# Swin blocks: another order of one chunk's operations on TensorE and the engines that feed it

**Profile.** The page is one execution under the profiler, slowest core; times in us unless marked ns, Lnnn a source line. Parts: engine busy times, 40 slices in busy tenths (PEclk is TensorE's granted clock), DMA queues, the critical chain, the costliest instruction groups (busy, mean ns, idle before and its releaser), DMA issues. The chain is left out here.

```text
span 6234.8 us, 106230 instructions
## 1 busy us (share of the span) xinstructions
PE 5761.4 (92%) x42656; PEld 2600.4 (42%) x42656; DVE 4267.6 (68%) x6781; ACT 3927.3 (63%) x4349; POOL 2597.6 (42%) x2260
## 2 busy tenths in 40 slices
PE   7999999999999969999999979999996999999566
PEld 2222222222222212222222226666664666666355
DVE  6666666666666639999999965666664556666477
ACT  4777777777777737677777744555553454445465
POOL 2565666656656631211212115555553444444000
PEclk9999999999999979999999988899997888888787
DMA  1110101101010021111111000000001111111243
GB/s 32 25 24 18 31 8 33 26 15 26 16 24 9 16 45 24 38 38 38 38 38 31 14 19 13 19 19 17 17 19 26 16 20 19 19 18 15 74 118 95
DMA packets 214411, 179.02 MB, mean 29 GB/s; under 512 B 175712, under 2 KB 178528, under 8 KB 204704
## 3 DMA queue, kind: packets, MB, share of 16 engines
q1 hardware_dynamic: 213920, 172.23, 12.4%
HBM read 112.78 MB, written 47.71 MB: 26 GB/s over the span
## 5 line engine op out<-in xcount | busy, mean ns | idle before, releaser
L214 POOL TENSOR_TENSOR a_sum_p<-a_sum_p,a_p 128x512 f32<-128x512 f32 x960 | 1231.4, 1283 | 733.7 <-ACT a_p L265 731.3
L265 ACT ACTIVATE a_p<-a_s_ps 128x1024 f32<-128x1024 f32 x1024 | 1042.2, 1018 | 435.7 <-PE a_s_ps L460 430.3
L714 DVE TENSOR_SCALAR_CACHE_REDUCE a_p<-a_s_ps 128x1024 f32<-128x1024 f32 x1024 | 1212.8, 1222 | 68.2 <-PE a_s_ps L778 38.7
L680 ACT ACTIVATE a_p<-a_p,a_nrow 128x4096 f32<-128x4096 f32 x256 | 949.7, 3710 | 411.8 <-DVE a_nrow L717 411.8
L473 PE MATMUL a_acc<-a_p,a_vt 128*64 128x512 f32 x4096 | 1104.5, 618 | 0.6 <-ACT a_accs L251 0.6
L790 PE MATMUL a_acc<-a_p,a_vs 128*64 128x512 f32 x4096 | 999.3, 609 | 1.1 <-ACT a_res L687 0.9
L345 DVE TENSOR_SCALAR_CACHE_REDUCE a_srow<-a_s_ps 128x1024 f32<-128x1024 f32 x512 | 626.5, 1224 | 345.8 <-PE a_s_ps L448 345.0
L355 DVE TENSOR_REDUCE a_mparts<-a_s_ps 128x1 f32<-128x1024 f32 x512 | 626.3, 1223 | 239.3 <-PE a_s_ps L448 239.3
L987 POOL TENSOR_TENSOR w_p<-w_p,w_nmx 128x1024 f32<-128x1024 f32 x256 | 486.6, 1901 | 634.2 <-DVE w_nmx L1120 634.2
L448 PE MATMUL a_s_ps<-a_ks,a_qs 96*128 96x512 f16 x2048 | 627.3, 388 | 17.7 <-DMA a_ks<-a_hb 12.9
L460 PE MATMUL a_s_ps<-a_qs,a_ks 97*128 97x512 f16 x2048 | 620.7, 385 | 2.6 <-DMA a_qs<-a_mrow 2.1
(11 more groups left out here) (167 smaller groups left out, 7582.7 us busy)
## 6 DMA issues: line engine op xcount, KB each, us to landing
bl_s<-bl_drow SPq DMA_DIRECT2D x8, 2048.0 KB, 7.5
a_xa<-x SPq DMA_DIRECT2D x8, 1024.0 KB, 7.4
a_xr<-x SPq DMA_DIRECT2D x16, 512.0 KB, 6.7
a_rden<-a_rrow SPq DMA_DIRECT2D x64, 128.0 KB, 2.9
after_attention<-a_res SPq DMA_DIRECT2D x64, 128.0 KB, 2.4
a_xa<-after_attention SPq DMA_DIRECT2D x8, 1024.0 KB, 7.6
a_xr<-after_attention SPq DMA_DIRECT2D x16, 512.0 KB, 8.5
a_qs<-a_packed SPq DMA_DIRECT2D x32, 256.0 KB, 4.5
```

Of the source, the lines that this page charges most:

```text
L214: e.tensor_tensor(sum_p[:, y], sum_p[:, y], p[:, kt % NP, CH:UQ], ALU.add).then_inc(addp_done, 1)
L265: e.activation(p[:, kt % NP], s_ps[:, slot_b(kt)].rearrange("p a n -> p (a n)"), ACT.Exp).then_inc(exp_done, 1)
L680: e.activation(p[:, s], p[:, s], ACT.Exp, bias=nrow[:, s:s + 1], accum_out=z[:, s:s + 1]).then_inc(exp_done, 1)
L714: e.tensor_scalar(p[:, s, c * PW:c * PW + PW], s_ps[:, c % 2].rearrange("p a n -> p (a n)"), 1.0, None, ALU.mult, ALU.max, accum_out=nm[:, ...
```

**Starting point.**

| what | before |
|---|---|
| median of 3 runs (lowest to highest), us | 6249.13 (6235.43 to 6255.25) |
| profiled execution: its time, us | 6236.65 |
| profiled execution: its span, us | 6234.8 |
| mean granted TensorE clock over the span | 0.931 |
| TensorE matmul busy over the span | 92% |
| VectorE, ScalarE, GpSimd busy over the span | 68%, 63%, 42% |
| first score matmuls of the Swin blocks at, us | 3736.3 |
| last score matmuls of the Swin blocks at, us | 5787.9 |

**Computes.**

```python
def _block(x, H, W, shift, mask, n1g, n1b, qw, qb, pw, pb, rpb, n2g, n2b, f1w, f1b, f2w, f2b):
    shortcut = x
    h = layernorm(x, n1g, n1b).reshape(B, H, W, Cc)
    if shift > 0:
        h = jnp.roll(h, (-shift, -shift), (1, 2))
    xw = ...                                     # windows of 8 x 8 positions
    q, k, v = (xw @ qw + qb) ...                 # 8 heads of 8 channels
    attn = jnp.einsum('bhnd,bhmd->bhnm', q * SCALE, k) + bias   # and the mask, where shifted
    attn = jax.nn.softmax(attn, axis=-1)
    o = jnp.einsum('bhnm,bhmd->bhnd', attn, v) ...
    x = shortcut + (o @ pw + pb)
    h2 = layernorm(x, n2g, n2b)
    return x + (gelu(h2 @ f1w + f1b) @ f2w + f2b)

t = layernorm(t, pe_g, pe_b)
for i, shift in enumerate((0, 4)):
    t = _block(t, 64, 64, shift, ...)
```

**Change tried.** The operations and their data stay as they are, and no buffer, semaphore or wait is added or taken away. What changes is the order in which the engines issue the parts of a step. On TensorE, the second MLP layer moves from behind the transposes of `u` = 0 to ahead of the products, the `pe` sums of squares go ahead of the products, the projection goes behind the products, the mean of the second normalisation goes behind the transposes of `u` = 1, its sums of squares move from `u` = 1 to `u` = 2, its spread goes to the end of `u` = 2, and the first MLP layer moves from the end of `u` = 2 to `u` = 3, behind `values`. GpSimd, ScalarE and VectorE follow: the row maxima come directly behind the bias, and `power(1, c)` and `variance(1, c)` move to `u` = 2.

```diff
--- before.py
+++ after.py
@@ -995,12 +995,12 @@
                     power(0, a * LA)
                 if quad(n + 1):
                     subtract(n + 1)
+                if u == 1 and a is not None:
+                    power(0, a * LA + LA - 1)
+                if u == 2 and c is not None:
+                    power(1, c)
                 if u == 2 and quad(n + 2):
                     keys(n + 2)
-                if u == 1 and a is not None:
-                    power(0, a * LA + LA - 1)
-                if u == 1 and c is not None:
-                    power(1, c)
 
         @block.scalar
         def _(e):
@@ -1054,12 +1054,10 @@
                     variance(0, a * LA)
                 if u == 1 and has_a:
                     squares(0, a * LA + LA - 1)
-                if u == 1 and has_c:
-                    squares(1, c)
                 if u == 2 and has_a:
                     scaled(0, a * LA + LA - 1, "norm1", a)
                 if u == 2 and has_c:
-                    scaled(1, c, "norm2", c)
+                    variance(1, c)
                 if u == 3 and has_c:
                     gelu(c)
                 if quad(n):
@@ -1068,14 +1066,16 @@
                     turned(c)
                 if u == 0 and has_a and LA == 2:
                     scaled(0, a * LA, "pe", a)
+                if u == 1 and has_c:
+                    squares(1, c)
                 if u == 1 and has_a:
                     variance(0, a * LA + LA - 1)
-                if u == 1 and has_c:
-                    variance(1, c)
                 if u == 3 and b is not None and LA == 2:
                     squares(0, b * LA)
                 if quad(n + 1):
                     exponentials(n + 1)
+                if u == 2 and has_c:
+                    scaled(1, c, "norm2", c)
 
         @block.vector
         def _(e):
@@ -1168,39 +1168,35 @@
                 has_a, has_c = a is not None, c is not None
                 if quad(n + 1):
                     add_bias(n + 1)
+                    maxima(n + 1)
+                if u == 0 and f is not None:
+                    finished(f)
                 if u == 0 and quad(n - 1):
                     outputs(n - 1)
+                if u == 0 and has_a and LA == 2:
+                    normal(0, a * LA)
                 if u == 1 and has_c:
                     residual(c)
-                if u == 3 and has_a:
-                    values(a, 1)
-                if quad(n + 1):
-                    maxima(n + 1)
-                if u in (1, 3) and quad(n - 1):
-                    outputs(n - 1)
                 if u == 1 and has_a:
                     if LA == 1:
                         e.wait_ge(x_loaded[a % NC], (a // NC + 1) * 16 * XD)
                     centre(0, a * LA + LA - 1, t[:, a % NC])
+                if u == 2 and has_a:
+                    normal(0, a * LA + LA - 1)
+                if u == 3 and has_a:
+                    values(a, 1)
+                    values(a, 0)
+                if u and quad(n - 1):
+                    outputs(n - 1)
                 if u == 1 and has_c:
                     centre(1, c, x2[:])
                 if u == 2 and has_a:
-                    normal(0, a * LA + LA - 1)
+                    key_query(a)
                 if u == 2 and has_c:
                     normal(1, c)
-                if u == 2 and quad(n - 1):
-                    outputs(n - 1)
-                if u == 2 and has_a:
-                    key_query(a)
-                if u == 0 and has_a and LA == 2:
-                    normal(0, a * LA)
-                if u == 0 and f is not None:
-                    finished(f)
                 if u == 3 and b is not None and LA == 2:
                     e.wait_ge(x_loaded[b % NC], (b // NC + 1) * 16 * XD)
                     centre(0, b * LA, x[:, b % NC])
-                if u == 3 and has_a:
-                    values(a, 0)
 
         @block.tensor
         def _(e):
@@ -1335,41 +1331,41 @@
                 has_a, has_c = a is not None, c is not None
                 if quad(n + 1):
                     scores(n + 1)
+                if u == 0 and f is not None:
+                    second_layer(f)
+                if u == 0 and has_a and LA == 2:
+                    square_sums(0, a * LA)
+                if u == 3 and has_a:
+                    values(a)
+                if u == 3 and has_c:
+                    hidden(c)
+                if quad(n - 1):
+                    products(n - 1)
                 if u == 1 and has_c:
                     projection(c)
-                if u == 3 and has_a:
-                    values(a)
-                if quad(n - 1):
-                    products(n - 1)
-                if u == 0 and has_a and LA == 2:
-                    square_sums(0, a * LA)
                 if u == 1 and has_a:
                     if LA == 2:
                         second_mean(a)
                     else:
                         first_mean(a)
-                if u == 1 and has_c:
-                    third_mean(c)
                 if u == 2 and has_a:
                     spread(0, a * LA + LA - 1)
                 if u == 2 and has_c:
-                    spread(1, c)
+                    square_sums(1, c)
                 if quad(n):
                     transposes(n)
-                if u == 0 and f is not None:
-                    second_layer(f)
                 if u == 0 and has_c:
                     turn_o(c)
                 if u == 0 and has_a and LA == 2:
                     spread(0, a * LA)
+                if u == 1 and has_c:
+                    third_mean(c)
                 if u == 1 and has_a:
                     square_sums(0, a * LA + LA - 1)
-                if u == 1 and has_c:
-                    square_sums(1, c)
                 if u == 2 and has_a:
                     query_key(a)
                 if u == 2 and has_c:
-                    hidden(c)
+                    spread(1, c)
                 if u == 3 and b is not None and LA == 2:
                     first_mean(b)
 
```

**Outcome.** The edit saved 2.7% of the run time.

The changed kernel took 6078.85 us (median of 4 runs, 6073.98 to 6084.99), the kernel before 6245.20 us beside it. The ratio is 0.9734, with a 95% interval from 0.9715 to 0.9753: 166 us less, faster by 2.7%.

What follows compares the result with a forecast made beforehand. The prediction took TensorE to bound both Swin blocks, so only its clock and waits could change the time: 6249 us less 75 us of clock plus 35 us of waits, about 6210 us, range 6120 to 6285 us.

Steps and rivals of the forecast that it cites:

- TensorE bounds both blocks: Both Swin blocks: TensorE busy 289 and 284 of 300 us, work unchanged, so only waits and clock can change the time.
- the clock cost about 240 us: Both Swin blocks, granted clock 0.90 and 0.86: full recovery is worth about 240 us, about a third (75 us) expected.
- The reason given for the small share: Sums of squares, products and again sums of squares still stand within some 6 us, so only about 75 us return.
- pulling the 2-column sums apart: The two adjoining sums of squares: separating these 2-column matmuls was to bring back about a third of the clock loss, 75 us.
- the clock falls where few columns stand in a row: Right behind the two sums of squares: scores take 1.88 instead of 1.09 us, products 1.90 instead of 1.11 us.
- new waits cost 35 us net: Swin blocks, 64 chunks: new waits less savings were put at half a microsecond a chunk, 35 us in all.
- The stall at the first norm's spread: Spread behind only scores and products, its variance behind the second norm's squares: some 0.8 us of new wait per chunk.
- The wait of the scores for the transposed copy: Scores' wait of 1.20 us should not shrink, as GELU with its table load now runs just ahead of that copy.
- the 0.4 us a chunk: Earlier maxima and the second MLP layer ahead of the products were to save about this much waiting.
- The way to the other side: Clock falls as often, low activity only rearranged and lengthened by the spread's stall: 6285 us; chance of slower overall 0.23.

**Why the prediction was right and wrong.**

The forecast was 6210 us, in a range down to 6120 us; the kernel took 6079 us. The direction and the kind of cause were right, the size was too small.

The main cause of the outcome is TensorE's clock. The same 42,656 matmuls took 168.8 us less busy time in a span shorter by 158.0 us, and the granted clock in the Swin blocks rose from 0.90 to 0.98 (unshifted) and from 0.86 to 0.99 (shifted). Five groups of matmuls, the attention's products, scores and transposes and the spreads of the two norms, account for 165.8 us of it. In a stretch of 700 us of the unshifted block the clock fell to half speed 32 times in 22 chunks before, and 4 times in 24 chunks after.

- That TensorE bounds both blocks, and that its work stays: right. It was busy for 289 of 300 us before and for 293 after in the unshifted block, for 284 and 275 in the shifted one, with as many instructions in all.
- That the clock cost about 240 us and would come back by about a third, 75 us: this is the step that failed. The bound held, the share was wrong: 168.8 us came back, some 70%. The reason given for the small share was that sums of squares, products and sums still stand within some 6 us. They do, and in the new order all of them run at full speed in 20 of 24 chunks of the unshifted block; in the other four the clock falls at the spread.
- That the change works by pulling the 2-column sums apart: only part of the mechanism. The forecast saw the falls behind the two sums; the clock of the kernel before also fell at step `u` = 0, the first of a chunk's four, in 10 of 22 chunks of the unshifted block. In the new order of the other steps, with step `u` = 1 as before and only the sums kept apart, the kernel took 6246 us, as long as before; with the second norm's 512-column mean behind the transposes as well, 6110 us. With that mean behind the transposes but the sums together, it took 6261 us. Both moves without the new order of step `u` = 0 and of VectorE gave 6239 us, no gain, and the clock fell at `u` = 0 in 15 of 22 chunks of the unshifted block; with that new order it did so there in none. The new order of the other steps alone, with `u` = 1 and the sums as before, gave 6191 us, 48 us less than the kernel before beside it. No part made the whole gain by itself, and taking any of the three away cost 129 us or more against 6110 us.
- That the clock falls where few columns stand in a row, which the forecast took from the slow scores and products behind the sums: borne out at that place. A second 512-column mean put between the two sums made the kernel before 22 us faster, eight more 2-column passes there made it 126 us slower, a difference of 148 us for about the same added time.
- That new waits cost 35 us net: the sign was right, the size too large (and its own terms, 0.8 less 0.4 us a chunk, make 26 us over 64 chunks). TensorE's time without matmuls grew by 10.8 us. The stall at the first norm's spread was forecast as 0.8 us a chunk and came to 0.34 us (20.7 us in 61 times). The wait of the scores for the transposed copy stayed, as forecast (50.9 us before, 52.4 us after). Not foreseen were 23.3 us for the attention's output in the shifted block, 10.6 us ahead of the second norm's spread (2.0 before), and that most of the wait for the first norm's squares (20.8 to 2.3 us) would go. The waits for the exponentials (16.6 us) went, the way of the 0.4 us a chunk that earlier maxima and the second MLP layer's place were to save.
- The way to the other side, that the clock falls as often as before because the narrow work is only rearranged, did not come about in the changed kernel. It is what the part-changes did: of the six kernels that lack one or more parts of it, four ended between 6239 and 6305 us.

What stays open is why the clock falls in one chunk and not in the next with the same order. In the kernel with both moves but the old order of `u` = 0, the slow spreads of the unshifted block began 95.57 us apart, in every third chunk, and between two of them the clock fell twice at `u` = 0. The stretch from the mean to the query and key products has the order of the changed kernel, where the clock falls there in 4 chunks of 24. The timing within the chunk may decide; no run isolates it.

The Trainium skill, page "TensorE: Matmul & The Clock Gate", section "What's actually happening", says that the slow clock is the default and that activity releases it, with two levels, 1.2 and 2.4 GHz. The trace agrees on the two levels: in the kernel before, the same 16 score matmuls took 1.09 us, or 1.98 us at 5035.37 us, nearly twice.

**What to carry to other kernels.**

Where TensorE is nearly always busy and the same instruction shows two durations, list its slow copies by place before looking at waits: here they were worth 166 us and the waits nothing. Look for stretches in which the passes are narrow, and put a wide one that is needed anyway into them; then measure the order as a whole, since here parts of a good order were worth between 48 us and nothing, and one move alone cost 73 us. Count the falls by place for each of them: an order that clears one place can leave another. A forecast for such a change should carry a range from nothing to the whole price of the slow clock.

**What the runs showed of the hardware.**

The clock fell while TensorE was hardly ever idle. In the unshifted block of the kernel before it was busy for 288.75 of 300 us, with no wait of its matmuls longer than 0.42 us, and still had a clock of 0.90. The Trainium skill, page "TensorE: Matmul & The Clock Gate", section "Why this matters for your kernels", asks for TensorE to be kept busy without idle gaps between bursts. By that rule nothing was to be gained in that stretch; the trace shows the clock at 0.90 beside a TensorE that is busy for 96% of it, and at 0.98 with the same operations in another order.

More work can take less time: about 1.0 us of added 512-column passes a chunk, between the two sums of squares of the kernel before, shortened it by 22 us.

A fall, once it has a place, can keep it, in every chunk or in every few. In the kernel with both moves and the old order of `u` = 0, slow spreads of the shifted block began at 5153.76, 5184.40, 5215.07 and 5245.74 us, in chunks some 30.6 us apart and at the same place of each. In the changed kernel those of the unshifted block began at 4075.02, 4221.81, 4368.60 and 4515.38 us, 146.8 us apart: in every fifth chunk.
